# Turning h and the gated values of a vision tower through DRAM and VectorE instead of TensorE

## The diff under test

Three things change in the tower. g is stored to DRAM, loaded back in runs and turned on VectorE (`gt`, `gs`) as x2 is, and TensorE's `turn_g` is left only for the last pair. h is turned on VectorE first (`ht`), stored from there to DRAM, and loaded back by tiles; its moments follow (`hm`). h has two buffers, and wo writes other PSUM banks. The order of steps is new, with five FFN tiles of a pair (two before) done in the pair after the next. All of it is served by one SyncE stream, `serve_pair`. Features are dealt to the two halves alternately instead of in blocks. Behind the tower the numbers of `keep_busy` products differ, some go to other banks, and the search steps are loaded in the tower.

```diff
-        LATE = 2
+        LATE = 5
         ORDER = order(
-            "kvu0 kvu1 q xt F14 kvu2 o0 kvu3 xs F15 kvu4 o1 kvu5 f0 kv o2 keep f1 f2 heads tok f3 b0 f4 b1 f5 turn_g "
-            "f6 b2 f7 wo b3 f8 norm turn_h f9 b4 f10 b5 f11 f12 f13")
+            "kvu0 l3 kvu1 l4 q F11 l5 kvu2 o0 kvu3 F12 kvu4 o1 kvu5 F13 kv F14 F15 xt xs heads keep tok ht f0 b0 f1 f2 "
+            "b1 f3 f4 b2 o2 f5 f6 f7 gt gs f8 hm f9 f10 wo norm")
...
-            def turn_x(i, j):
+            def by_feature_group(dram, j):
+                return dram[j].rearrange("(t r) (g f) -> g r t f", r=s.run, g=GROUPS)
+
+            def by_tile(dram, j):
+                return dram[j].rearrange("(i t p) d -> p i t d", i=PAIR, t=2)
+
+            def store_runs_of_h(p, j):
+                sp.wait_ge(h_blocks, 2 * p)
+                for g in range(GROUPS):
+                    sp.dma_start(by_feature_group(h_dram, j)[g],
+                                 h_runs[g * BLOCK:g * BLOCK + s.run]).then_inc(h_stored, 16)
+
+            def load_h(p, j):
+                sp.wait_ge(h_stored, 16 * GROUPS * p)
+                sp.dma_start(h[:, j], by_tile(h_dram, j)).then_inc(h_in, 16)
+
+            def store_work(p, j, made, dram, stored):
+                sp.wait_ge(made, 2 * p + 2)
+                sp.dma_start(by_tile(dram, j), work).then_inc(stored, 16)
+
+            def load_runs(p, j, stored, dram, landed):
+                sp.wait_ge(stored, 16 * (p + 1))
+                for g in range(GROUPS):
+                    sp.dma_start(runs[g * BLOCK:g * BLOCK + s.run], by_feature_group(dram, j)[g]).then_inc(landed, 16)
+
+            def serve_pair(i, j, pixels=True):
+                p = 2 * i + j
+                if pixels:
+                    load(2 * i + j + 4, j)
...
+                if not is_last:
+                    store_work(p, j, g_made, g_dram, g_stored)
+                    store_runs_of_h(p + 1, (j + 1) % 2)
+                    load_runs(p, j, g_stored, g_dram, g_in)
+                    load_h(p + 1, (j + 1) % 2)
+                store(i, j)
+                if not is_last:
+                    store_work(p, j, x2_made, x2_dram, x2_stored)
+                    load_runs(p, j, x2_stored, x2_dram, x2_in)
...
+            def runs_of_h(i, j):
...
+                for m in range(s.halves):
+                    dve.wait_ge(h_t_made, 2 * p + m + 1)
+                    dve.transpose(h_runs[:, :, m::2], windows(h_t[:, m])).then_inc(h_blocks, 1)
...
+            def turn_runs(p, landed, turned, high_before, low_before, before):
+                dve.wait_ge(landed, 16 * GROUPS * (p + 1))
+                since(dve, high_before, before)
+                since(dve, low_before, before)
                 for m in range(s.halves):
-                    dve.transpose(x2_t[:, m], x2_runs[:, :, m::2]).then_inc(x2_turned, 1)
+                    dve.transpose(turned_runs[:, m], runs[:, :, m::2]).then_inc(turned, 1)
...
             pe.wait_ge(copied, fills)
-            keep_busy(3)
-            place_ties(1)
-            keep_busy(4)
             turn_chosen(wide, 2, 0)
...
-            keep_busy(24)
+            keep_busy(28)
```

More of the change, by code:

```diff
@@ L132, in load, with tower @@
                 eng.dma_start(into, self.x[where, g]).then_inc(self.raw_in[slot], 16)
-def tower(nc, s, w, loaded_pixels, tok_w, tok_b, pos, mats, patterns, h2_dram, x2_dram):
+def tower(nc, s, w, loaded_pixels, tok_w, tok_b, pos, mats, patterns, search_steps, h2_dram, x2_dram,
+          h_dram, g_dram):
     with ExitStack() as ctx:
@@ L208, in tower @@
                 at = 0 if m == 4 else m * D
-                groups.append(("mat", [mat_nat[:, m, e, d * P:(d + 1) * P] for e in range(s.halves)],
+                groups.append(("mat", [half_columns(mat_nat[:, m, e], d) for e in range(s.halves)],
                                [t[:, d, at:at + D] for t in dst]))
@@ L228, in tower @@
         pixels_turned, newton_step, scale_made = sem("pixels_turned"), sem("newton_step"), sem("scale_made")
-        patch_low, h_low, stats_made, moments_made = sem("patch_low"), sem("h_low"), sem("stats_made"), sem("moments_made")
+        patch_low, h_low = sem("patch_low"), sem("h_low")
+        stats_made = [sem(f"stats{n}_made") for n in range(2)]
+        moments_made = [sem(f"moments{n}_made") for n in range(2)]
         gate_made, kv_masked, head_sq_made = sem("gate_made"), sem("kv_masked"), sem("head_sq_made")
@@ L277, in order @@
                     for step in text.split()]
-        LATE = 2
+        LATE = 5
         ORDER = order(
-            "kvu0 kvu1 q xt F14 kvu2 o0 kvu3 xs F15 kvu4 o1 kvu5 f0 kv o2 keep f1 f2 heads tok f3 b0 f4 b1 f5 turn_g "
-            "f6 b2 f7 wo b3 f8 norm turn_h f9 b4 f10 b5 f11 f12 f13")
+            "kvu0 l3 kvu1 l4 q F11 l5 kvu2 o0 kvu3 F12 kvu4 o1 kvu5 F13 kv F14 F15 xt xs heads keep tok ht f0 b0 f1 f2 "
+            "b1 f3 f4 b2 o2 f5 f6 f7 gt gs f8 hm f9 f10 wo norm")
         FIRST = order(
-            "O0 kvu0 O1 kvu1 O2 q B0 B1 p0 B2 kvu2 B3 B4 kvu3 B5 p1 kvu4 o0 kvu5 p2 kv o1 o2 p3 heads tok p4 b0 b1 "
-            "p5 turn_g b2 wo b3 p6 norm turn_h p7 b4 b5")
+            "O0 kvu0 O1 kvu1 O2 q B0 B1 p0 B2 kvu2 B3 B4 kvu3 B5 p1 kvu4 o0 kvu5 p2 kv o1 o2 p3 heads tok ht p4 b0 b1 "
+            "p5 b2 gt gs p6 hm p7 wo norm")
         FINAL = order(
[L287 to L290, removed]
+            "kvu0 kvu1 q F11 kvu2 kvu3 F12 kvu4 kvu5 F13 kv F14 F15 xt xs heads keep f0 f1 f2 f3 f4 f5 turn_g f6 f7 f8 "
+            "wo f9 f10 norm f11 f12 f13 f14 f15 turn_x keep_last")
+        for steps, kinds in ((ORDER, (("f", FFN - LATE), ("o", CHANS), ("b", 3))), (FINAL, (("f", FFN),)),
+                             (FIRST, (("o", CHANS), ("b", 3), ("O", CHANS), ("B", s.ksubs), ("p", 8)))):
             for kind, count in kinds:
@@ L293, in tower @@
         assert [n for what, n in ORDER if what == "F"] == list(range(FFN - LATE, FFN))
+        assert [n for what, n in ORDER if what == "l"] == list(range(3, s.ksubs))
         LAST = s.pairs - 1
@@ L314, in run_pair @@
                     continue
+                if what == "l":
+                    if "b" in steps:
+                        steps["b"](2 * i + j + 1, (j + 1) % 2, n)
+                    continue
                 if what not in steps:
@@ L323, in run_pair @@
                     steps[what](2 * i + j - 1)
+                elif what in ("gt", "gs"):
+                    steps[what](2 * i + j)
                 elif what in "ob":
@@ L326, in run_pair @@
                         steps[what](2 * i + j + 2, j, n)
-                elif what in ("tok", "turn_h"):
+                elif what in ("tok", "ht", "hm"):
                     if j == 0:
@@ L390, in turn_x @@
-                for g in range(GROUPS):
-                    sp.dma_start(x2_runs[g * BLOCK:g * BLOCK + s.run], runs[g]).then_inc(x2_in, 16)
+                is_last = isinstance(p, int) and p == LAST
+                if not is_last:
[7 more added lines that the diff above has]
+                    load_runs(p, j, x2_stored, x2_dram, x2_in)
@@ L393, in _ @@
             for e in range(s.halves):
-                for h in range(2):
-                    rows = tok_w[e * P:(e + 1) * P].rearrange("e (g h x) -> h e g x", h=2, g=4)
-                    sp.dma_start(tok_nat[:, e, h].rearrange("p (g x) -> p g x", g=4), rows[h]).then_inc(tok_in, 16)
+                for u in range(2):
+                    rows = tok_w[e::s.halves].rearrange("e (g h x) -> h e g x", h=2, g=4)
+                    sp.dma_start(tok_nat[:, e, u].rearrange("p (g x) -> p g x", g=4), rows[u]).then_inc(tok_in, 16)
@@ L407, in _ @@
             for j in range(2):
-                load(j + 4, j)
-                store(0, j)
-                turn_x(0, j)
+                serve_pair(0, j)
             with sp.Fori(1, s.quads - 2) as i:
                 for j in range(2):
-                    load(2 * i + j + 4, j)
-                    store(i, j)
-                    turn_x(i, j)
+                    serve_pair(i, j)
             for i in (s.quads - 2, s.quads - 1):
                 for j in range(2):
-                    store(i, j)
-                    if 2 * i + j != LAST:
-                        turn_x(i, j)
+                    serve_pair(i, j, pixels=False)
             for j in range(2):
@@ L487, in tok, with first_turn_h @@
                     last.then_inc(tok_done, 1)
-            def turn_h(i, j):
-                p = 2 * i + j
-                pe.wait_ge(h_t_made, 2 * p + 2)
+            def first_turn_h():
+                pe.wait_ge(h_t_made, 2)
                 for img in range(PAIR):
-                    since(pe, h2_made, 2 * p - 1 + img)
                     for t in range(2):
                         for m in range(s.halves):
-                            last = pe.transpose(gb[2 + img][0:T, t * D + m * P:t * D + (m + 1) * P],
+                            last = pe.transpose(gb[TURN_H[img]][0:T, t * D + m * P:t * D + (m + 1) * P],
```

(121 more changed lines are left out.)

91 lines of the change are left out of this document (47 added, 44 removed).

## The computation

```python
# x: 64 images of 3 x 224 x 224; 196 tokens of 256 each
h = patches(x) @ W.T + b + pos                       # "tok"
n = layernorm(h)
q = relu(n @ Wq.T) / 4;  k = relu(n @ Wk.T) / 4      # 16 heads of 16
v = n @ Wv.T;            u = silu(n @ Wu.T)
kv = k.T @ v                                         # per head
g = srms_norm(q @ kv) * u                            # the gated values
h2 = h + g @ Wo.T                                    # "wo"
x2 = layernorm(h2)
acts = gelu(x2 @ input_patterns.T).mean(over tokens) # "ffn": 2048 patterns
# then, per image: top 256 of acts, a product, top 128, softmax, a product, top 256, a product;
out = h2 + that_row                                  # "route", behind the tower
```

## Baseline

| what | value |
|---|---|
| time, median of 3 (lowest to highest) | 1595.66 us (1594.33 to 1595.83) |
| profiled execution: time, span | 1593.74 us, 1592.0 us |
| mean granted clock of TensorE | 0.966 |
| busy in the span: PE, DVE, ACT | 1488.7, 980.1, 921.6 us |
| window 120 to 1300 us: busy PE, DVE, ACT; clock | 1180.0, 729.3, 739.8 us; 1.00 |
| window 1400 to 1450 us: busy PE; clock | 39.59 us; 0.90 |
| window 1450 to 1500 us: busy PE; clock | 28.79 us; 0.62 |
| ScalarE split of pixels (patch_hi, 128x392), mean | 520 ns |
| VectorE split of pixels (patch_lo, 128x392), mean | 557 ns |
| VectorE turning (128x448), mean | 621 to 624 ns |
| in one pair: heads of TensorE, start and length | 708.76 us, 1.91 us |
| in the same pair: tok of TensorE, first product | 710.42 us |

### Profiler output for the unedited kernel

The page is one execution under the profiler, slowest core; times in us unless marked ns, Lnnn a source line. Parts: engine busy times, 40 slices in busy tenths (PEclk is TensorE's granted clock), DMA queues, the critical chain, the costliest instruction groups (busy, mean ns, idle before and its releaser), DMA issues. The chain is left out here.

```text
span 1592.0 us, 33962 instructions
## 1 busy us (share of the span) xinstructions
PE 1488.7 (94%) x10720; PEld 1393.4 (88%) x10720; DVE 980.1 (62%) x2510; ACT 921.6 (58%) x3299; POOL 121.4 (8%) x246
## 2 busy tenths in 40 slices
PE   8799999999999999999999999999999999876781
PEld 7699999999999999999999999999999998763670
DVE  6766666666666666666666666666666644375576
ACT  5466666666666666666666666666666656660330
POOL 2000000000000000000000000000000000000000
PEclk9899999999999999999999999999999999997785
DMA  8322212222222222222222222222220111267007
GB/s 207 104 66 67 66 57 63 61 56 61 61 65 65 65 65 65 65 65 62 60 61 60 60 60 60 61 65 65 65 65 24 26 26 27 102 232 296 1 2 323
DMA packets 116176, 124.41 MB, mean 78 GB/s; under 512 B 67498, under 2 KB 98594, under 8 KB 115106
## 3 DMA queue, kind: packets, MB, share of 16 engines
q1 hardware_dynamic: 115202, 123.12, 26.3%
q10 hardware_dynamic: 928, 0.69, 0.2%
HBM read 85.61 MB, written 38.13 MB: 78 GB/s over the span
## 5 line engine op out<-in xcount | busy, mean ns | idle before, releaser
L734 ACT ACTIVATE ffn<-ffn 128x196 f32<-128x196 f32 x1024 | 327.7, 320 | 205.9 <-PE ffn L604 205.9
L604 PE MATMUL ffn<-x_t_hi,pat_w_hi 128*128 128x392 f32 x1024 | 358.3, 350 | 1.4 <-DVE x_t_lo L889 1.4
L604 PE MATMUL ffn<-x_t_hi,pat_w_lo 128*128 128x392 f32 x1024 | 348.1, 340 | 0.0
L604 PE MATMUL ffn<-x_t_lo,pat_w_hi 128*128 128x392 f32 x1024 | 347.9, 340 | 0.0
L604 PEld LDWEIGHTS ffn<-x_t_hi,pat_w_hi 128*128 128x128 f32 x1024 | 192.3, 188 | 5.5 <-DVE x_t_lo L889 1.5
L604 PEld LDWEIGHTS ffn<-x_t_lo,pat_w_hi 128*128 128x128 f32 x1024 | 193.3, 189 | 1.2
L734 ACT ACTIVATION_READ_ACCUMULATOR ffn<-ffn 128x1 f32 x1024 | 192.6, 188 | 0.0
L604 PEld LDWEIGHTS ffn<-x_t_hi,pat_w_lo 128*128 128x128 f32 x1024 | 192.4, 188 | 0.0
L532 PE MATMUL gen<-qkvu_w_hi,h_t_hi 128*98 128x512 f32 (+1 forms) x512 | 173.0, 338 | 5.1 <-ACT q_t L683 4.9
L532 PE MATMUL gen<-qkvu_w_hi,h_t_lo 128*98 128x512 f32 (+1 forms) x512 | 172.6, 337 | 0.0
L532 PE MATMUL gen<-qkvu_w_lo,h_t_hi 128*98 128x512 f32 (+1 forms) x512 | 172.5, 337 | 0.0
(11 more groups left out here) (218 smaller groups left out, 2807.7 us busy)
## 6 DMA issues: line engine op xcount, KB each, us to landing
raw<-in_x_dram SPq DMA_DIRECT2D x752, 56.0 KB, 2.0
h_dram<-h SPq DMA_DIRECT2D x128, 98.0 KB
x_dram<-shared SPq DMA_DIRECT2D x31, 392.0 KB
pat_nat<-x_dram SPq DMA_DIRECT2D x124, 98.0 KB
process_nat<-ocess_input_weights_dram SPq DMA_DIRECT2D x8, 1024.0 KB, 4.8
process_t<-h_dram SPq DMA_DIRECT2D x8, 896.0 KB, 10.3
out_dram<-process_t SPq DMA_DIRECT2D x8, 896.0 KB, 5.9
h_early<-h_dram SPq DMA_DIRECT2D x4, 896.0 KB, 12.4
```

The costliest lines, as they stand in the source:

```text
L604: last = pe.matmul(fb[f % FFN_BANKS][:, 0:T2], a[:, d, f * P:(f + 1) * P], b[:, d, :], start=n == 0, stop=n == 3 * s.halves - 1)
L734: last = act.activation(cols, cols, ACT.Gelu, accum_out=gelu_sum[:, par, at:at + 1])
```

## Expected

TensorE, gapless in the tower, was taken as the bound: 11.5 us wait less 1.6 gained, 277 us over 28 pairs, plus 20 for clock, less about 5 behind the tower, gave 1888 us, between 1780 and 1960.

## On the chip

Run time went up by 22.1%.

The changed kernel took 1948.1 us (median of 4, 1945.7 to 1949.04) where the kernel before took 1595.43 us in the same comparison: a ratio of 1.221 (95% interval 1.2188 to 1.2231), 352.7 us slower. The profiled execution has a span of 1946.5 us and a mean granted clock of 0.887 (before 1592.0 us and 0.966).

The account below looks back on a forecast made before the run.

Parts of the forecast that it names:

- SyncE's queue: In each pair, g's DRAM trip queues behind pixel loads whose last eight wait for the late o2; g ready near 740.2.
- wait of TensorE before wo: TensorE stands before wo at 728.7, after eleven FFN tiles, and waits 11.5 us a pair for g.
- The number of pairs: Net loss of 9.9 us a pair, counted in the 28 pairs of the loop: 277 us.
- The gain: Two sets of eight identity products leave TensorE's pair: 0.70 us for g, about 0.88 for h, 1.6 us gained.
- the clock: Gaps in TensorE's work may lower the granted clock; 20 us added.
- the part behind the tower: The products behind the tower give back about 5 us.
- The strongest way to the other side: SyncE free sooner, g's trip ends within eleven tiles; 1.6 us of 31 pairs stay, 1545 us; chance of faster 0.14.

## Looking back

### Why the prediction was right

**The main cause: SyncE's queue.** The change makes wo, the product of TensorE that takes the gated values g, wait for a trip of g through DRAM, and SyncE issues the store of g only after all pixel loads of the pair. The last eight of these wait for the third turning of pixels on VectorE, which the new order puts late. That was the forecast, and it held: with the pixel loads alone put behind the trips of g and h in SyncE's list the kernel took 1593.5 us (one execution) and not 1948.1; with that turning alone moved forward it took 1614.75 us. In the changed kernel the wait of TensorE for g is 345.7 us, of which 340.2 us fall in the 28 pairs that load pixels in front of the store of g. Where the tower's last pairs load no pixels, the wait drops from 12.0 to 1.8 us a pair.

The Trainium skill states, on the page "DMA: Bandwidth & Descriptors", section "Anatomy of one DMA — SWDGE (gpsimd) path", that DMA engines do not wait on semaphores and that any such wait happens on the issuing sequencer before dispatch. The trace agrees: the store of g, whose data was complete at 1029.6 us, was issued at 1040.91, 0.14 us behind the end of the eight pixel issues.

**Its size.** The prediction built the wait from durations of the kernel before; the changed kernel shows them in one pair as follows.

| step | forecast | measured |
|---|---|---|
| end of heads (TensorE's products from which g is made) to end of the third pixel turning | 15.0 us | 14.9 us |
| eight pixel issues behind it | 4.1 us | 4.0 us |
| store of g issued to first turning of g | 8.0 us | 8.2 us |
| turning, high and low parts, to wo | 2.7 us | 2.9 us |
| wait of TensorE before wo | 11.5 us | 11.7 us (mean of the 28 pairs: 12.15) |

The number of pairs held by luck. It was given as the 28 pairs of the loop. The last two of these load no pixels and waited only 1.6 and 1.8 us, but the two pairs ahead of the loop, which were not counted, waited 16.1 and 12.0 us.

**The gain.** It was put at 1.6 us a pair for sixteen identity products, 0.70 us for the eight that turned g and 0.88 us for the eight that turned h. It is real and smaller. With only h sent through DRAM the period was 40.9 us against 41.5, which gives 0.6 us for h. With both sent and the pixel loads put behind them it was 41.5 us with 1.4 us of wait in it, which gives some 1.4 us for both, an estimate from these periods: gain and rest of the wait cancel.

**Where the sum fell short: 1888 against 1948 us.** The step that was mis-sized is the clock, for which 20 us were added without a sum behind them. After each long wait TensorE ran at a granted clock of 0.50 for about 5 us: 24 products 213 ns apart, where they are 118 ns apart without the wait. With the twelve products behind them that is 2.7 us a pair, some 74 us in 28 pairs. A run with 45 identity products put into the wait confirms it: in the pairs in which the clock held, the period was 52.0 us and not 54.6.

That full rate returns with activity is also what the Trainium skill says on "TensorE: Matmul & The Clock Gate", section "Part 1: The HAM clock gate (the "warmup" mystery)": the default state is throttled, and activity releases it. The trace agrees: TensorE worked on without a gap behind the wait, at a clock of 0.50 from 1052.0 to 1057.2 us and of 1.00 from 1060 to 1065 us.

The wait was the second part: 340.2 us in 28 pairs and not 28 times 11.5, 322 us. On the other side, the part behind the tower became 12.4 us shorter, not 5 us; its granted clock rose from 0.78 to 0.89.

**The strongest way to the other side** was that SyncE would be free sooner and the trip end within the eleven FFN tiles that TensorE does in front of wo, for 1545 us. It did not come. It did not come with a free queue either, where the pixel loads stood behind the trips: g then took 11.8 us from the issue of its store to wo. The eleven tiles last as long, but start 1.3 us before g is complete, and TensorE waited 1.5 us in the mean of the 30 pairs behind the first. Of the orders that were run, only the one with g turned on TensorE again, and h alone through DRAM with the pixel loads behind it, was faster than the kernel before: 1573.3 us, ratio 0.985, with 10.1 of the 19.6 us of span gained behind the tower and not by h.

### What to carry to other kernels

Before a transfer is put on the critical path, read the list of its issuing engine from the top: what stands ahead, and which late step of another engine that in turn waits for. A prefetch for later pairs belongs behind a transfer that a matmul of this pair waits for, even if it was harmless in front of a later one: in the kernel before, SyncE had issued the last pixel load 16.7 us before x2 was stored. Here an idle gap of 12 us cost TensorE its length and 2.7 us of slow products behind it; a saving of 1.6 us of matmuls was not worth a trip that came 1.5 us late.

### What the runs showed of the hardware that was not expected

- The clock after a wait: 11.7 us idle were followed by about 5 us in which products start 213 ns apart and not 118, at a granted clock of 0.50. Short waits went either way. With the third turning of pixels early, a wait of 1.90 us was followed by some eight fast products and then by slow ones (granted clock 0.50 from 964.2 to 967.4 us), and wo took 4.43 us, while a wait of 1.79 us in the pair before left it at 2.90. With the pixel loads moved back a wait of 2.08 us left wo at 2.92 us. With 45 identity products in front, waits of 1.8 to 2.3 us were followed by a wo of 4.2 to 4.4 us in some pairs and of 2.9 us in others. What decides between them no run here shows.
- A 128x128 f32 product of the identity shows as two instructions 0.113 us apart (80 products: 160 instructions, 18.03 us), while an f32 identity product used for turning shows as one (eight for h: 0.80 us).
- SyncE issues one pixel load each 0.51 us, so that the 24 of a pair take 12.3 us of its queue: nearly a third of the pair's 41.5 us.
